# First attention: the turned outputs of six head pairs move from the ring of max banks to the ring of score banks; ScalarE copies them out, GpSimd multiplies by the inverted row sums

## The chip, the cores and the metric

The kernel runs on the 8 cores of one Trainium2 chip. Its time is the device time of the slowest core in microseconds (us); lower is better. Each core has TensorE (matrix products, PE), VectorE (DVE), ScalarE (ACT), GpSimd (POOL) and SyncE (SP, which only issues DMAs here). Every engine works through its own queue in order, and engines wait for each other on semaphores. PSUM, where TensorE writes, is read by VectorE and ScalarE; GpSimd works on SBUF.

## The reference, cut to what matters

The program is two residual blocks of attention and a gated feed-forward. The change touches the first attention alone, which is this, for 4 batches of 1024 rows, 16 heads of 8 columns:

```python
qkv = (x @ w_qkv).reshape(B, L, 3, H, Dh)          # x is layer-normalised, L = 1024, H = 16, Dh = 8
attn = jnp.einsum('bhid,bhjd->bhij', q, k) * scale
attn = attn + phi_bias(L)[None, None]
attn = jax.nn.softmax(attn, axis=-1)
out = jnp.einsum('bhij,bhjd->bhid', attn, v)
out = out.transpose(0, 2, 1, 3).reshape(B, L, D) @ w_proj + b_proj
```

A core's share in this part is eight pairs of heads of one batch (NPAIR = 8).

## The kernel before, in words

`attend_a` runs eight pairs of heads, each in 16 steps (STEPS): two halves of 512 queries times eight blocks of 128 keys. Step numbers below are those within a pair, 0 to 15; g counts steps over all pairs. The order on every engine is written out by hand.

**TensorE** does in each step g: two score products (`score`, L1085) into the ring of three score banks `aa_psS`, interleaved with two products for the row maxima (`max_score`, L1093) of 14 steps later, into one of two double banks `aa_psM`; then the products with the values (`values`, L1155) of four steps earlier, into `aa_psO`. In step 4 the values are left out, and step 5 does two lots, because `aa_psO` must first be copied out. At the end of steps 4 and 12 it turns the finished maxima (`turn_max`, L1123), which also takes a use of the score ring. At the end of step 7 `turn_out` (L1130) turns the output of the pair before: four products of 36 columns each. Their result takes one use of the `aa_psM` ring in the kernel before.

**VectorE** reduces each `aa_psM` buffer to maxima (L1006), and after every eighth takes the smaller of two negated maxima (`most_of`, L1017). After the reduction of step 7 it does `normalize` for the pair before: the reciprocal of the row sums out of the turned output (L1024) and two multiplications by it (L1028), each 128 partitions by 64 elements.

**ScalarE** does two exponentials per step (L992), the copy of the turned maxima (L981), and after step 3 the copy of `aa_psO` to `aa_oT` (`take_out`, L973).

**GpSimd** multiplies the blocks near the diagonal (L940) in steps 0 to 3 and 12 to 15, multiplies `aa_oT` by a constant in step 4 (L945), makes the null values of the second attention in step 7 (L1296), splits the normalized output in step 9 (L875, L876), and splits the maxima into three parts for `turn_max` in steps 1 and 9 (`split_max`, L925 to L931).

The waits that guard the buffers: a score bank is written when the use three before it has been read (`exp_done`), and an `aa_psM` buffer when the use two before it has been read (`use_done`). After the last pair VectorE normalizes on its own.

Of the kernel before, what the change touches and what calls it, by code (L numbers as in the profile page):

```python
# [15 lines left out]
F32 = mybir.dt.float32  # L16
F16 = mybir.dt.float16
BF16 = mybir.dt.bfloat16
ALU = mybir.AluOpType
ACT = mybir.ActivationFunctionType  # L20
# [3 lines left out]
P = 128  # L24

B, L, D = 1, 1024, 128
NT = L // P
HA, DA = 16, 8
# [14 lines left out]
VG = DA + 1  # L43
# [745 lines left out]
def attend_a(nc, t, d):  # L789
# [8 lines left out]
    NPAIR = HA // 2  # L798
    KB = NT
    STEPS = 2 * KB  # L800
# [2 lines left out]
    FIRST_TURN = 9  # L803
    TURN = 4
    OUT = 7
    LAG = 4
    RING = 8
    SPLIT = 9
# [3 lines left out]
    def events(g):  # L812

        i, at = divmod(g, STEPS)
        out = [("max", g + LEAD)] if g + LEAD < TOTAL else []
        if at == OUT and i > 0:
            out.append(("out", i - 1))
        return out

    def turn_behind(g):  # L820
        G, rest = divmod(g + TURN, KB)
        return G if rest == 0 and 0 < G < 2 * NPAIR else None
# [3 lines left out]
    number = {e: r for r, e in enumerate(uses)}  # L826

    scored = [("turn", 0)]
    for g in range(TOTAL):
        scored += [("score", g, h) for h in range(2)]  # L830
        if turn_behind(g) is not None:
            scored.append(("turn", turn_behind(g)))
    taken = {e: n for n, e in enumerate(scored)}

    def nears(g):
# [9 lines left out]
    with ExitStack() as c:  # L845
        def sb(n, s, dt): return c.enter_context(nc.sbuf_tensor(n, s, dt))
# [9 lines left out]
        mT = sb("aa_mT", [3 * NT, P], BF16)  # L856
        oT = sb("aa_oT", [P, 512], F32)
        rsum = sb("aa_rsum", [P, NT // 2, 4], F32)
        warm = sb("aa_warm", [P, 1], F32)
        psS = [ps(f"aa_psS{i}", [P, 512], F32) for i in range(3)]  # L860
        psM = [ps(f"aa_psM{i}", [P, L], F32) for i in range(2)]
# [4 lines left out]

        def buffer_of(e):
            return psM[number[e] % 2]

        def split_steps(i):  # L870

# [38 lines left out]
        @block.gpsimd  # L910
        def _(pool):
            g_ = nc.gpsimd

            def split_max(G):

                by_head = mparts[:, 0:3 * NT].rearrange("p (h s t) -> p h s t", h=2, s=3)
                parts = [by_head[:, :, part, :] for part in range(3)]
                whole, rest = (x[:].rearrange("p (h t) -> p h t", h=2) for x in (most, mrest))

                if G == 0:  # L920
                    pool.wait_ge(m_zeroed, 1)
                else:
                    pool.wait_ge(s_ready, taken["turn", G - 1] + 1)
                pool.wait_ge(m_split, 5 * G + 1)
                g_.tensor_copy(parts[0], whole).then_inc(m_split, 1)  # L925
                pool.wait_ge(m_split, 5 * G + 2)
                g_.tensor_tensor(rest, whole, parts[0], ALU.subtract).then_inc(m_split, 1)
                pool.wait_ge(m_split, 5 * G + 3)
                g_.tensor_copy(parts[1], rest).then_inc(m_split, 1)
                pool.wait_ge(m_split, 5 * G + 4)  # L930
                g_.tensor_tensor(parts[2], rest, parts[1], ALU.subtract).then_inc(m_split, 1)  # L931

            def step(g):
                i, at = divmod(g, STEPS)
                half, kb = divmod(at, KB)
                if has_near(g):
                    pool.wait_ge(exp_done, taken["score", g, 1] + 1)
                    cols = kb % 4 * P
                    p = prob[:, g % RING, :, cols:cols + P]
                    g_.tensor_tensor(p, p, near[:, kb, :].unsqueeze(1).broadcast_to([P, 2, P]), ALU.mult)\  # L940
                      .then_inc(near_done, 1)
                if at == LAG and i > 0:

                    pool.wait_ge(oT_copied, i)
                    g_.tensor_tensor(oT[:], oT[:], t["aa_back"][:], ALU.mult).then_inc(oT_ready, 1)  # L945
                if at == NULLS_AT:
                    spread_null_values(nc, t, i)
                if at == SPLIT and 0 < i < NPAIR - 1:
                    pool.wait_ge(use_done, number["out", i - 1] + 1)
                    for n, (op, args) in enumerate(split_steps(i - 1)):  # L950
                        op(g_, *args).then_inc(o_split, 1)
                        pool.wait_ge(o_split, (i - 1) * 2 + n + 1)
                last = g + LEAD
                if (last + 1) % KB == 0 and last < TOTAL:
                    split_max(last // KB)

            split_max(0)
            null_values(nc, pool, t)
            pool.wait_ge(consts, 16 * A_CONSTS)
            for g in range(TOTAL):  # L960
                step(g)

        @block.scalar
        def _(act):
            nc.scalar.activation(warm[:], t["identf"][:, 0:1], ACT.Exp)

            def take_out(i):

                act.wait_ge(pv_done, i * STEPS + STEPS)
                if i > 0:  # L970

                    act.wait_ge(use_ready, number["out", i - 1] + 1)
                nc.scalar.activation(oT[:], psO[:], ACT.Copy).then_inc(oT_copied, 1)  # L973

            def take_turned(G):

                n = taken["turn", G]
                act.wait_ge(s_ready, n + 1)
                if G > 0:
                    act.wait_ge(m_loaded, 32 * G)  # L980
                nc.scalar.activation(mT[:], psS[n % 3][0:3 * NT, 0:P // 2].bitcast(BF16), ACT.Copy).then_inc(exp_done, 1)  # L981

            take_turned(0)
            for g in range(TOTAL):
                i, at = divmod(g, STEPS)
                for h in range(2):
                    n = taken["score", g, h]
                    act.wait_ge(s_ready, n + 1)
                    if h == 0 and g >= RING:

                        act.wait_ge(pv_done, g - RING + 1)
                    nc.scalar.activation(prob[:, g % RING, h, :], psS[n % 3][:], ACT.Exp).then_inc(exp_done, 1)  # L992
                if turn_behind(g) is not None:
                    take_turned(turn_behind(g))
                if at == LAG - 1 and i > 0:
                    take_out(i - 1)

        @block.vector
        def _(dve):
            v = nc.vector  # L1000
# [18 lines left out]

            def normalize(i):  # L1020

                o = buffer_of(("out", i))[:, 0:NT // 2 * 4 * VG].rearrange("p (c g e) -> p c g e", c=NT // 2, e=VG)
                dve.wait_ge(use_ready, number["out", i] + 1)
                v.reciprocal(rsum[:], o[:, :, :, DA]).then_inc(inverted, 1)  # L1024
                dve.wait_ge(inverted, 2 * i + 1)
                for h in range(2):
                    to = t["o_a"][:, :, i * 2 + h, :].rearrange("p (c f) e -> p f c e", f=2)
                    s = v.tensor_tensor(to, o[:, :, 2 * h:2 * h + 2, 0:DA].rearrange("p c f e -> p f c e"),  # L1028
                                        rsum[:, :, 2 * h:2 * h + 2].rearrange("p c f -> p f c").unsqueeze(3)
                                        .broadcast_to([P, 2, NT // 2, DA]), ALU.mult)  # L1030
                    s.then_inc(use_done if h else inverted, 1)
                dve.wait_ge(use_done, number["out", i] + 1)

# [7 lines left out]
            def take(e):  # L1041
                kind, which = e
                if kind == "max":
                    maximum(which)
                else:
                    normalize(which)
                    if which == NPAIR - 2:
                        split_output(which)
# [4 lines left out]
            for g in range(TOTAL):  # L1053
                for e in events(g):
                    take(e)
            dve.wait_ge(pv_done, TOTAL)
            dve.wait_ge(use_ready, number["out", NPAIR - 2] + 1)
            v.tensor_tensor(oT[:], psO[:], t["aa_back"][:], ALU.mult).then_inc(oT_ready, 1)
# [4 lines left out]
        def _(pe):  # L1063
            mm = nc.tensor
# [60 lines left out]
            def turn_out(i):  # L1125

                pe.wait_ge(oT_ready, i + 1)
                pe.wait_ge(use_done, number["out", i] - 1)
                for qc in range(NT // 2):
                    s = mm.matmul(buffer_of(("out", i))[:, qc * 4 * VG:(qc + 1) * 4 * VG], oT[:, qc * P:(qc + 1) * P],  # L1130
                                  t["aa_pick"][:], start=True, stop=True)
                s.then_inc(use_ready, 1)

            def values(g):

# [34 lines left out]
            for g in range(TOTAL):  # L1170
# [21 lines left out]
                for kind, which in events(g):  # L1192
                    if kind == "out":
                        turn_out(which)
            for g in range(TOTAL - LAG, TOTAL):
                values(g)
            pe.wait_ge(exp_done, len(scored))
# [1114 lines left out]
```

## Time and profile before

| | |
|---|---|
| median of 3 runs | 577.72 us (577.71 to 579.13) |
| the profiled execution's own time | 577.5 us |
| its span on the slowest core (core 1) | 575.7 us |
| spans of the eight cores | 572.2 to 575.7 us |
| granted TensorE clock, mean of each core | 0.979 to 0.985 |
| busy: PE, DVE, ACT, POOL | 535.0, 435.3, 416.6, 280.6 us |

The own time is 1.8 us more than the span: what lies around the program on the slowest core. The first attention lies at about 29 to 209 us of the span. The rows further down take one pair's period in it, from step 8 of a pair to step 8 of the next.

### The profile page before, as it was taken

How to read it: one execution, taken by the hardware profiler on the slowest of the kernel's cores; microseconds unless marked ns; L12 is line 12 of the kernel's file. 1: busy time of each engine (PE TensorE's matmuls, PEld its weight loads, DVE VectorE, ACT ScalarE, POOL GpSimd, SP SyncE). 2: the span in 40 equal slices, each digit the busy share in tenths (PEclk: the TensorE clock that was granted, in tenths of full speed). 3: DMA queues.
4: the chain of work that ended last, by engine and by line, in shares of the span. 5: the costliest groups of instructions: out<-in, count | busy, mean ns of one | idle time of the engine just before them, and what ended most of it. 6: DMA issues, size and time to landing. Idle time of an engine off the chain costs nothing. (4 is left out here: it accounts for less than half of the span.)

```text
span 575.7 us, 16583 instructions; the slowest of 8 cores (572.2 to 575.7 us)
## 1 busy us (share of the span) xinstructions
PE 535.0 (93%) x6603; PEld 339.5 (59%) x6603; DVE 435.3 (76%) x781; ACT 416.6 (72%) x827; POOL 280.6 (49%) x387
## 2 busy tenths in 40 slices
PE   3999999999999998999889999998989899999987
PEld 2433333333333345674456898895459688989864
DVE  4599999999999115159986998966986799896361
ACT  2607998898899833448855889896995488989742
POOL 5124645755664530107834566663880356656130
PEclk9999999999999999999987999998999799999999
DMA  4422112211201029004540000002144000000440
GB/s 114 153 53 65 36 17 50 68 42 44 66 3 45 3 75 330 35 1 96 129 114 18 3 3 4 4 3 65 30 122 110 2 4 4 3 4 3 146 149 19
DMA packets 30301, 32.17 MB, mean 56 GB/s; under 512 B 7309, under 2 KB 24983, under 8 KB 29599
## 3 DMA queue, kind: packets, MB, share of 16 engines
q1 hardware_dynamic: 30057, 30.91, 19.6%
q8 instruction: 54, 0.88, 0.7%
q10 hardware_dynamic: 168, 0.20, 0.2%
q14 instruction: 22, 0.18, 0.1%
HBM read 21.73 MB, written 1.84 MB: 41 GB/s over the span
## 5 line engine op out<-in xcount | busy, mean ns | idle before, releaser
L992 ACT ACTIVATE aa_prob<-aa_psS 128x512 f32<-128x512 f32 x256 | 138.8, 597 | 20.7 <-PE aa_psS L1085 17.8
L1006 DVE TENSOR_REDUCE aa_mx<-aa_psM 128x2 f32<-128x1024 f32 x128 | 148.4, 1217 | 4.7 <-PE aa_psM L1093 4.5
L1871 ACT ACTIVATE tb_hi<-b_psS 128x512 f16<-128x512 f32 x144 | 88.1, 612 | 31.2 <-PE b_psS L1765 25.8
L1923 POOL TENSOR_TENSOR tb_lo<-tb_full,tb_hi 128x512 f16<-128x512 f32 x64 | 73.9, 1157 | 71.2 <-ACT tb_full L1871 70.5
L1398 DVE TENSOR_REDUCE tb_nm<-b_psM 128x1 f32<-128x512 f32 (+7 forms) x128 | 92.0, 751 | 11.6 <-PE b_psM L1375 10.3
L1764 PE MATMUL b_psS<-tb_qa,tb_ka 128*128 128x128 f16 x576 | 89.6, 222 | 2.4 <-DMA tb_qb<-tb_turned 0.6
L1765 PE MATMUL b_psS<-tb_qb,tb_kb 94*128 94x128 f16 x576 | 89.3, 222 | 0.0
L1871 ACT ACTIVATE tb_full<-b_psS 128x512 f32<-128x512 f32 x144 | 88.3, 613 | 0.0
L1085 PE MATMUL aa_psS<-aa_q,aa_k 51*128 51x512 bf16 x256 | 80.6, 382 | 4.5 <-ACT aa_prob L992 3.6
L1093 PE MATMUL aa_psM<-aa_k,aa_q 48*128 48x512 bf16 x256 | 72.8, 382 | 0.0
L1944 DVE TENSOR_TENSOR tb_lo<-tb_full,tb_hi 128x512 f16<-128x512 f32 x80 | 56.0, 700 | 17.6 <-ACT tb_full L1871 17.1
L1799 PE MATMUL b_psO<-tb_v,tb_hi 128*128 128x65 f16 x576 | 66.5, 194 | 0.9 <-POOL tb_lo L1923 0.9
L1801 PE MATMUL b_psO<-tb_v,tb_lo 128*128 128x65 f16 x576 | 66.7, 194 | 0.0
L1800 PE MATMUL b_psO<-tb_v,tb_hi 128*128 128x64 f16 x576 | 66.4, 192 | 0.0
L940 POOL TENSOR_TENSOR aa_prob<-aa_prob,aa_near 128x256 f32<-128x256 f32 x64 | 46.5, 732 | 37.3 <-ACT aa_prob L992 37.3
L1764 PEld LDWEIGHTS b_psS<-tb_qa,tb_ka 128*128 128x128 f16 x576 | 55.7, 99 | 5.6 <-ACT tb_full L1871 3.5
L1765 PEld LDWEIGHTS b_psS<-tb_qb,tb_kb 94*128 94x128 f16 x576 | 57.1, 99 | 0.3 <-issue 0.3
L1799 PEld LDWEIGHTS b_psO<-tb_v,tb_hi 128*128 128x128 f16 x576 | 54.2, 98 | 4.5 <-ACT tb_full L1871 1.0
L1373 PE MATMUL b_psM<-tb_kc,tb_qb 91*128 91x512 f16 x192 | 51.7, 342 | 2.6 <-DVE tb_nm L1398 1.4
L1800 PEld LDWEIGHTS b_psO<-tb_v,tb_hi 128*128 128x128 f16 x576 | 53.0, 98 | 0.8 <-issue 0.3
L1801 PEld LDWEIGHTS b_psO<-tb_v,tb_lo 128*128 128x128 f16 x576 | 53.0, 97 | 0.0
L1085 PEld LDWEIGHTS aa_psS<-aa_q,aa_k 51*128 51x128 bf16 x256 | 17.1, 94 | 44.6 <-ACT aa_prob L992 37.4
(266 smaller groups left out, 1095.6 us busy)
## 6 DMA issues: line engine op xcount, KB each, us to landing
tw<-in_tw_dram SPq DMA_DIRECT2D x2, 2048.0 KB, 13.3
perm<-in_perm_dram SPq DMA_DIRECT2D x8, 256.0 KB, 2.9
tb_kb<-tb_ka SPq DMA_DIRECT2D x8, 256.0 KB, 3.8
tb_ka<-tb_ka SPq DMA_DIRECT2D x8, 256.0 KB, 3.7
tb_qa<-in_tw_dram SPq DMA_DIRECT2D x1, 2048.0 KB, 10.4
tb_ka<-in_tw_dram SPq DMA_DIRECT2D x1, 2048.0 KB, 15.7
parts<-pa_parts SPq DMA_DIRECT2D x3, 512.0 KB, 2.9
tb_qb<-tb_qa SPq DMA_DIRECT2D x6, 256.0 KB, 3.2
```

What stands on the lines that cost most here:

```text
L992: nc.scalar.activation(prob[:, g % RING, h, :], psS[n % 3][:], ACT.Exp).then_inc(exp_done, 1)
L1006: v.tensor_reduce(mx[:, part, :, tile], buffer_of(("max", u))[:].rearrange("p (h q) -> p h q", h=2), AX.X, ALU.max, negate=True).then_inc( ...
L1085: mm.matmul(psS[n % 3][:], head(k, rows[h], i * 2 + h, kb * P, (kb + 1) * P), head(q, rows[h], i * 2 + h, half * 512, half * 512 + 512), s ...
L1093: return mm.matmul(buffer_of(("max", u))[:, h * 512:h * 512 + 512], head(q, qk_rows[h], p * 2 + h, qb * P, (qb + 1) * P), head(k, qk_rows[ ...
L1398: ins = v.tensor_reduce(nm[:, q:q + 1], M[:, col:col + (q + 1) * P], AX.X, ALU.max, negate=True)
L1764: m.matmul(out, row("ka", P, n, *keys), row("qa", P, n, *queries), start=True, stop=False)
L1765: ins = m.matmul(out, row("kb", B_ROWS, n, *keys), row("qb", B_ROWS, n, *queries), start=False, stop=(q != kb))
L1799: m.matmul(out, hi[:, r, cols], v1, start=False, stop=False, skip_group_check=True)
L1800: m.matmul(out[:, 0:DB], hi[:, r, cols], v2, start=False, stop=False, skip_group_check=True)
L1801: ins = m.matmul(out, lo[:, r, cols], v1, start=False, stop=(q == kb), skip_group_check=True)
L1871: a.activation(to[:, r, :], psS[(par + u) % 2][:], ACT.Exp).then_inc(s["exp_done"], 1)
L1923: p.tensor_tensor(lo[:, r, :], full[:, r, :], hi[:, r, :], ALU.subtract).then_inc(s["lo_pool"], 1)
```

## The change

For the pairs 0 to 5 the turned output no longer takes a use of `aa_psM`. `turn_out` writes it into the next of the three score banks, at the same place of TensorE's order. ScalarE copies the 128 x 144 elements to a new SBUF tile `aa_turned`, behind the two exponentials of step 7. VectorE takes the reciprocal of the row sums from `aa_turned` after the reduction of step 8 (INVERT). GpSimd does the two multiplications in step 9, ahead of the split. Pairs 6 and 7 are normalized by VectorE as before. `take_out` no longer waits for the turned output of the pair before.

```diff
-        if at == OUT and i > 0:
+        if at == OUT and i == NPAIR - 1:
             out.append(("out", i - 1))
         return out
+    def out_behind(g):
+        i, at = divmod(g, STEPS)
+        return i - 1 if at == OUT and 0 < i < NPAIR - 1 else None
...
+        if out_behind(g) is not None:
+            scored.append(("out", out_behind(g)))
...
+        turned = sb("aa_turned", [P, NT // 2 * 4 * VG], F32)
+        def whole_of(i):
+            return 3 * min(i, NPAIR - 2) + 2 * max(i - (NPAIR - 2), 0)
...  GpSimd
                 if at == SPLIT and 0 < i < NPAIR - 1:
-                    pool.wait_ge(use_done, number["out", i - 1] + 1)
+                    pool.wait_ge(inverted, whole_of(i - 1) + 1)
+                    for h in range(2):
+                        g_.tensor_tensor(*weighed(by_column(turned), i - 1, h)).then_inc(inverted, 1)
+                    pool.wait_ge(inverted, whole_of(i))
...  ScalarE
                 act.wait_ge(pv_done, i * STEPS + STEPS)
-                if i > 0:
-                    act.wait_ge(use_ready, number["out", i - 1] + 1)
...
+                if out_behind(g) is not None:
+                    n = taken["out", out_behind(g)]
+                    act.wait_ge(s_ready, n + 1)
+                    if out_behind(g) > 0:
+                        act.wait_ge(inverted, whole_of(out_behind(g)))
+                    nc.scalar.activation(turned[:], psS[n % 3][:, 0:NT // 2 * 4 * VG], ACT.Copy).then_inc(exp_done, 1)
...  VectorE
+                i, at = divmod(g, STEPS)
+                if at == INVERT and 0 < i < NPAIR - 1:
+                    dve.wait_ge(exp_done, taken["out", i - 1] + 1)
+                    if i > 1:
+                        dve.wait_ge(inverted, whole_of(i - 1))
+                    v.reciprocal(rsum[:], by_column(turned)[:, :, :, DA]).then_inc(inverted, 1)
...  TensorE
             def turn_out(i):
                 pe.wait_ge(oT_ready, i + 1)
-                pe.wait_ge(use_done, number["out", i] - 1)
+                ringed = ("out", i) in taken
+                if ringed:
+                    n = taken["out", i]
+                    pe.wait_ge(exp_done, n - 2)
+                    to = psS[n % 3]
+                else:
+                    pe.wait_ge(use_done, number["out", i] - 1)
+                    to = buffer_of(("out", i))
```

VectorE's order around step 8 of the pairs 1 to 6, before (`aa_mx<-aa_psM` is one step's reduction, a count is one of steps in a row):

```order
L1017 TENSOR_TENSOR aa_most<-aa_mx 128x8
L1006 TENSOR_REDUCE aa_mx<-aa_psM 128x2 x6
L1024 RECIPROCAL aa_rsum<-aa_psM 128x16
L1028 TENSOR_TENSOR o<-aa_psM,aa_rsum 128x2x4x8 x2
L1006 TENSOR_REDUCE aa_mx<-aa_psM 128x2 x2
L1017 TENSOR_TENSOR aa_most<-aa_mx 128x8
```

and after the change, on the same engine at the same place:

```order
L1046 TENSOR_TENSOR aa_most<-aa_mx 128x8
L1035 TENSOR_REDUCE aa_mx<-aa_psM 128x2 x7
L1088 RECIPROCAL aa_rsum<-aa_turned 128x16
L1035 TENSOR_REDUCE aa_mx<-aa_psM 128x2
L1046 TENSOR_TENSOR aa_most<-aa_mx 128x8
```

The two multiplications have left VectorE, and the reciprocal stands between the reductions of steps 8 and 9, where it stood between those of steps 7 and 8. ScalarE's order from step 4 on, before (the 16 exponentials are those of steps 5 to 12):

```order
L973 ACTIVATE aa_oT<-aa_psO 128x512
L992 ACTIVATE aa_prob<-aa_psS 128x512 x2
L981 ACTIVATE aa_mT<-aa_psS 24x128
L992 ACTIVATE aa_prob<-aa_psS 128x512 x16
L981 ACTIVATE aa_mT<-aa_psS 24x128
```

and after, for the same steps of ScalarE:

```order
L996 ACTIVATE aa_oT<-aa_psO 128x512
L1015 ACTIVATE aa_prob<-aa_psS 128x512 x2
L1004 ACTIVATE aa_mT<-aa_psS 24x128
L1015 ACTIVATE aa_prob<-aa_psS 128x512 x6
L1023 ACTIVATE aa_turned<-aa_psS 128x144
L1015 ACTIVATE aa_prob<-aa_psS 128x512 x10
L1004 ACTIVATE aa_mT<-aa_psS 24x128
```

One copy has come in behind the exponentials of step 7. GpSimd's order in the steps 7 to 9, after the change (before, the row with `aa_turned` is not there and the rest is the same):

```order
L968 TENSOR_TENSOR aa_oT<-aa_oT,aa_back 128x512
L1338 TENSOR_SCALAR null_v<-null_split,null_diag 96x16x65
L974 TENSOR_TENSOR o<-aa_turned,aa_rsum 128x2x4x8 x2
L898 CAST opart<-o 128x8x16
L899 TENSOR_TENSOR opart<-o,opart 128x8x16
L948 CAST aa_mparts<-aa_most 128x2x4
```

The multiplications stand between the null values of step 7 and the split, and the split of the maxima is queued behind them.

## Rows read from the trace of the kernel before

**Rows 1.** The page's first part: busy us (share of the span), instructions.

```profile
PE 535.0 (93%) x6603; PEld 339.5 (59%) x6603; DVE 435.3 (76%) x781; ACT 416.6 (72%) x827; POOL 280.6 (49%) x387
```

**Rows 2.** One period, step 8 to step 8: us, then each engine's busy us.

```profile
74.75:94.86 20.11, 19.52 (x236) 7.28 (x236) 19.33 (x21) 17.98 (x35) 12.16 (x20) 1.00 0.17 33
```

**Rows 3.** VectorE in order of time: start, us, work, [idle before <- releaser].

```profile
74.86 0.26 DVE L1024 RECIPROCAL aa_rsum<-aa_psM 128x16 f32<-128x16 f32 x1 [0.31 <-PE aa_psM L1130]
75.15 0.35 DVE L1028 TENSOR_TENSOR o<-aa_psM,aa_rsum 128x64 f32<-128x64 f32 x2
75.54 2.36 DVE L1006 TENSOR_REDUCE aa_mx<-aa_psM 128x2 f32<-128x1024 f32 x2
77.93 0.17 DVE L1017 TENSOR_TENSOR aa_most<-aa_mx 128x8 f32<-128x8 f32 x1
78.02 9.13 DVE L1006 TENSOR_REDUCE aa_mx<-aa_psM 128x2 f32<-128x1024 f32 x8
...
92.30 2.36 DVE L1006 TENSOR_REDUCE aa_mx<-aa_psM 128x2 f32<-128x1024 f32 x2 [0.32 <-PE aa_psM L1093]
```

**Rows 4.** TensorE in order of time, same period; L1085 opens each step.

```profile
74.75 0.39 PE L1085 MATMUL aa_psS<-aa_q,aa_k 51*128 51x512 bf16 x1
...
74.98 0.38 PE L1085 MATMUL aa_psS<-aa_q,aa_k 51*128 51x512 bf16 x1
...
75.86 0.39 PE L1085 MATMUL aa_psS<-aa_q,aa_k 51*128 51x512 bf16 x1
...
79.19 0.39 PE L1085 MATMUL aa_psS<-aa_q,aa_k 51*128 51x512 bf16 x1
79.29 0.50 PE L1093 MATMUL aa_psM<-aa_k,aa_q 48*128 48x512 bf16 x2
...
80.40 0.23 PE L1123 MATMUL aa_psS<-identb,aa_mparts 128*128 128x128 bf16 x1
80.56 0.39 PE L1085 MATMUL aa_psS<-aa_q,aa_k 51*128 51x512 bf16 x1
...
89.81 0.39 PE L1085 MATMUL aa_psS<-aa_q,aa_k 51*128 51x512 bf16 x1 [0.49 <-ACT aa_prob L992]
...
91.62 0.39 PE L1085 MATMUL aa_psS<-aa_q,aa_k 51*128 51x512 bf16 x1
...
93.84 1.08 PE L1130 MATMUL aa_psM<-aa_pick,aa_oT 128*128 128x36 f32 x8
94.86 0.39 PE L1085 MATMUL aa_psS<-aa_q,aa_k 51*128 51x512 bf16 x1
```

**Rows 5.** Waits of 74.75 to 194 us: waiter, releaser, us, times, longest.

```profile
DVE aa_rsum L1024 <- PE aa_psM L1130: 1.8, 6, 0.3
DVE aa_mx L1006 <- PE aa_psM L1093: 1.6, 5, 0.3
```

**Rows 6.** ScalarE in order of time, same period.

```profile
80.66 0.27 ACT L981 ACTIVATE aa_mT<-aa_psS 24x128 bf16<-24x128 bf16 x1
...
88.66 0.61 ACT L973 ACTIVATE aa_oT<-aa_psO 128x512 f32<-128x512 f32 x1
89.13 1.11 ACT L992 ACTIVATE aa_prob<-aa_psS 128x512 f32<-128x512 f32 x2
...
92.04 2.20 ACT L992 ACTIVATE aa_prob<-aa_psS 128x512 f32<-128x512 f32 x4 [0.72 <-PE aa_psS L1085]
95.28 1.09 ACT L992 ACTIVATE aa_prob<-aa_psS 128x512 f32<-128x512 f32 x2 [1.04 <-PE aa_psS L1085]
```

**Rows 7.** GpSimd in order of time, same period.

```profile
75.57 0.29 POOL L875 CAST opart<-o 128x128 f16<-128x128 f32 x1 [1.69 <-DVE o L1028]
75.95 0.43 POOL L876 TENSOR_TENSOR opart<-o,opart 128x128 f16<-128x128 f32 x1
78.26 0.19 POOL L925 CAST aa_mparts<-aa_most 128x8 bf16<-128x8 f32 x1 [1.89 <-DVE aa_most L1017]
...
79.19 0.20 POOL L931 TENSOR_TENSOR aa_mparts<-aa_mrest,aa_mparts 128x8 bf16<-128x8 f32 x1
```

More of the change, by code:

```diff
@@ L805, in attend_a @@
     OUT = 7
+    INVERT = 8
     LAG = 4
@@ L868, in buffer_of, with weighed, by_column @@
             return psM[number[e] % 2]
+        def whole_of(i):
+            return 3 * min(i, NPAIR - 2) + 2 * max(i - (NPAIR - 2), 0)
+        def weighed(o, i, h):
+            to = t["o_a"][:, :, i * 2 + h, :].rearrange("p (c f) e -> p f c e", f=2)
+            return (to, o[:, :, 2 * h:2 * h + 2, 0:DA].rearrange("p c f e -> p f c e"),
+                    rsum[:, :, 2 * h:2 * h + 2].rearrange("p c f -> p f c").unsqueeze(3)
+                    .broadcast_to([P, 2, NT // 2, DA]), ALU.mult)
+        def by_column(x):
+            return x[:, 0:NT // 2 * 4 * VG].rearrange("p (c g e) -> p c g e", c=NT // 2, e=VG)
         def split_steps(i):
@@ L1020, in normalize @@
             def normalize(i):
-                o = buffer_of(("out", i))[:, 0:NT // 2 * 4 * VG].rearrange("p (c g e) -> p c g e", c=NT // 2, e=VG)
+                o = by_column(buffer_of(("out", i)))
                 dve.wait_ge(use_ready, number["out", i] + 1)
+                dve.wait_ge(inverted, whole_of(i))
                 v.reciprocal(rsum[:], o[:, :, :, DA]).then_inc(inverted, 1)
-                dve.wait_ge(inverted, 2 * i + 1)
+                dve.wait_ge(inverted, whole_of(i) + 1)
                 for h in range(2):
[L1027 to L1030, printed above, removed]
+                    s = v.tensor_tensor(*weighed(o, i, h))
                     s.then_inc(use_done if h else inverted, 1)
@@ L1127, in turn_out @@
                 pe.wait_ge(oT_ready, i + 1)
-                pe.wait_ge(use_done, number["out", i] - 1)
+                ringed = ("out", i) in taken
[6 more added lines that the diff above has]
+                    to = buffer_of(("out", i))
                 for qc in range(NT // 2):
-                    s = mm.matmul(buffer_of(("out", i))[:, qc * 4 * VG:(qc + 1) * 4 * VG], oT[:, qc * P:(qc + 1) * P],
+                    s = mm.matmul(to[:, qc * 4 * VG:(qc + 1) * 4 * VG], oT[:, qc * P:(qc + 1) * P],
                                   t["aa_pick"][:], start=True, stop=True)
-                s.then_inc(use_ready, 1)
+                s.then_inc(s_ready if ringed else use_ready, 1)
             def values(g):
@@ L1194, in _ @@
                         turn_out(which)
+                if out_behind(g) is not None:
+                    turn_out(out_behind(g))
             for g in range(TOTAL - LAG, TOTAL):
```

## The prediction

> **What bounds the kernel now.** I read the busy shares first, then one period of a pair, then the three engines in it in order of time. Over the whole span TensorE is the busiest engine, 535.0 us or 93% [rows 1]. In the first attention the picture is closer. One pair takes 20.11 us from step 8 to step 8, and in it TensorE is busy 19.52 us, VectorE 19.33, ScalarE 17.98 and GpSimd 12.16 [rows 2]. These sums invite a quick answer, that VectorE is nearly full and anything taken from it shortens the period. The order of events has to say whether that holds, because a span on ScalarE or VectorE overlaps the next one and so counts more than it occupies.
>
> TensorE's plain step is 1.11 us (74.75 to 75.86). Sixteen of them are 17.76. The rest of the period, 2.35 us, is in a few places [rows 4]: the turning of the output takes 1.02 us (93.84 to 94.86); step 12 takes 1.37 instead of 1.11 (79.19 to 80.56), which is the turning of the maxima and a late start of the max product, 79.29 for 79.19; steps 4 and 5, with the turning, the two lots of values and a stall of 0.49 us released by ScalarE, hold the rest, some 1.07. That stall has no part of the normalization in it: ScalarE copies the output at 88.66 and reaches the next exponential at 89.13 [rows 6].
>
> VectorE's side [rows 3]: it waits 0.31 us for the turned output, takes the reciprocal at 74.86 and the two products at 75.15, and begins the reduction of step 8 at 75.54. Back to back two reductions start 2.36 - 1.22 = 1.14 us apart, where 1.22 is one reduction (9.13 us for eight gives seven distances of 1.13 and the last one's 1.22). So the reduction of step 9 starts at 75.54 + 1.14 = 76.68. From 78.02 it runs eight without a gap, 1.13 apart, a shade slower than TensorE's 1.11. That is why TensorE has to wait in step 12: the reduction of step 10 began at 78.02 and ended at 79.24, and the max product that wants its buffer starts at 79.29, 0.10 late. Later VectorE is ahead again: at 92.30 it has been idle 0.32 us for TensorE. The wait for the turned output comes six times in the stretch of 74.75 to 194 us, 1.8 us in all, that for a max product five times, 1.6 us [rows 5]: every pair repeats the pattern.
>
> So TensorE's own stream makes the period, and VectorE adds the 0.10 us of step 12 and whatever shifts the reductions of steps 9 to 12.
>
> **The change part by part.** It acts on six periods.
>
> *TensorE.* The same four products stand at the same place. They now want the score bank that was read three uses earlier, by the second exponential of step 6. The four exponentials of steps 6 and 7 start at 92.04 and take 2.20 us [rows 6], so the second ends near 92.04 + 0.53 + 0.60 = 93.17, ahead of 93.84. The score of step 8 now wants the first exponential of step 7, the third of that row, which ends at 92.04 + 1.06 + 0.60 = 93.70, ahead of 94.86. Cost: nothing, by 0.67 and 1.16 us of cover.
>
> *The `aa_psM` buffer.* The max product of step 8 no longer has the turned output ahead of it in the ring. It wasn't held: step 8 starts right behind `turn_out`, at 94.86. Gain on TensorE: nothing.
>
> *VectorE, what goes.* The idle 0.31, the reciprocal and both products, from about 74.55 to 75.54, are 0.99 us. But the reduction of step 8 needs its own max products, and these are behind `turn_out` in TensorE's order. The shortest way from a step's start to its reduction is 92.30 - 91.62 = 0.68 us [rows 3, 4]. So the reduction of step 8 can start at 74.75 + 0.68 = 75.43, where it started at 75.54. Of the 0.99 us only 0.11 is a gain; the rest becomes idle time.
>
> *VectorE, what comes.* The reciprocal goes in between the reductions of steps 8 and 9. It reads SBUF, which no reciprocal in these rows does. Call what it adds c. Below, c = 0 would be a fully overlapped one. A small SBUF operation, `most_of`, lets the next reduction start 0.09 us after its own start (77.93 to 78.02). Above, the overlap of 0.08 is lost, and there are two gaps of 0.04 and the 0.26 us it took from PSUM: c = 0.42. I take 0.15, nearer to the small operation, since its input has long been there: the copy is over before 95.6 (below), and the reduction of step 8 ends at 96.7. The reduction of step 9 then starts at 75.43 + 1.14 + c against 76.68, a shift of c - 0.11: between -0.11 and +0.31, and 0.04 us with my value.
>
> *Where the shift goes.* The max product of step 12 already waits for VectorE, and from there the reductions at 1.13 against steps of 1.11 leave VectorE no time to catch up. So the shift passes to TensorE nearly whole, once a period. Downward it ends at -0.10, when that wait is gone. Six periods: -0.6 to +1.9 us, and +0.24 with my value.
>
> *ScalarE.* The copy of 128 x 144 from PSUM has as neighbours 0.27 us for 24 x 128 and 0.61 for 128 x 512, which occupies 89.13 - 88.66 = 0.47 [rows 6]. It can start when `turn_out` is done, at 94.96, 0.10 after step 8 begins, as the reciprocal did after 74.75. ScalarE is idle there: the exponential of step 8 starts at 95.28 after 1.04 us of waiting. A copy of 0.3 us ends at 95.26. With 0.47 the exponential starts at 95.43, 0.15 late, and ends at 96.03; the score that wants its bank is the second of step 9, at 94.86 + 1.11 + 0.23 = 96.20 (0.23 from 74.75 and 74.98 [rows 4]). Cost: nothing, and behind it ScalarE has room. Without the idle 1.04 us it would cost up to 0.47 a pair.
>
> *GpSimd.* The products of 128 x 64 lie between 0.20 us for 8 columns and 0.43 for 128 [rows 7]; on the line between, 0.31 each. The reciprocal is done near 76.9; two products, 0.62, then the split that takes 75.57 to 76.38, 0.81, and small gaps: about 78.5. Behind it is the split of the maxima, which began at 78.26 and ended at 79.39, so it ends near 79.7. TensorE turns the maxima at 80.40 [rows 4]. Cover left: about 0.7 us. Before, the split of the maxima waited 1.89 us for VectorE.
>
> The Trainium skill, "GPSIMD Engine Reference", section "Engine selection", speaks against this part: elementwise work belongs on VectorE, and GpSimd is about twice as slow for two inputs. By that page the two products would take about 2 x 0.35 = 0.70 us, an estimate from VectorE's 0.35 us for both. The sum would be the same by the rule and by the row, since 0.08 us more than my 0.62 is inside GpSimd's cover.
>
> The same skill, "VectorE: DVE Perf Modes", section on the TRN2 errata, gives VectorE 58 fixed cycles from SBUF and 120 from PSUM at 0.96 GHz. By that the reciprocal would be 0.06 us shorter than from PSUM and the upper end 0.4 us lower, an estimate from that page.
>
> *Sum:* 577.5 (the profiled execution) + 0.2 = 577.7. The median of the three runs is 0.2 above that execution, so 577.9 on the median's scale.
>
> **The rivals.**
>
> *VectorE is the bound, and the change pays in full.* For it speak 19.33 us busy of 20.11, and eight reductions without a gap. It would give 0.99 - 0.15 = 0.84 us a pair, 5.0 in all: 572.9 on the median's scale. Against it: the time is freed while VectorE has nothing to reduce, since TensorE is in `turn_out` for 1.02 us, and VectorE is idle again at 92.30. It needs TensorE to have a shorter step than the 1.11 that I read. 10%.
>
> *The reciprocal costs its whole length, on the other side.* In place of a wait between steps 7 and 8 there is an operation between two reductions that TensorE waits for. With c = 0.42 the shift is 0.31 a pair, 1.9 in all: 579.6. It is slower than before by more than 0.3% (1.7 us) only from c = 0.40 on, as 0.29 a pair is needed. For it: `most_of` breaks the row of reductions in the same manner. Against it: `most_of` waits for the reduction ahead of it and the reciprocal doesn't. 6%.
>
> *GpSimd is late for the turning of the maxima.* The 0.7 us of cover is gone if each product takes 0.66 us or more, 0.35 above my value; every 0.1 us more per product then costs 1.2 us over six pairs, so 0.80 each gives +1.7: 579.6. No row of GpSimd is near that for so few elements. 3%.
>
> *ScalarE's copy holds up the scores.* It must occupy over 0.64 us before the second score of step 9 waits. At 0.3 us above that it costs 0.3 x 6 = 1.8: 579.7. The copy of 512 columns occupies 0.47. 3%.
>
> **How the numbers follow.** My forecast, no change beyond 0.3%, has 78%: the whole span of the unknown c up to 0.40 lies within it. 0.3% or 1.7 us is about what a measurement of this kernel can tell from no change; its three runs lie 1.4 us apart. The range has the two ends of the shift, 577.7 - 0.6 = 577.1 and 577.7 + 1.9 = 579.6, and 0.5 below and 0.2 above for the median's scatter: 576.6 to 579.8. The first rival stays outside with 10%, and about half of the two last. Faster: 10%. Slower: 6 + 3 + 3 = 12%.
>
> **What the profile after would show.** The distance from one `turn_out` to the next stays at 20.1, within 0.3. VectorE's busy time in a period falls by about 0.45, and its idle time before the reduction of step 8 is about 0.9 us, released by TensorE. That reduction starts 0.68 us after its step. The reciprocal is shorter than 0.26 us, and the next reduction starts 0.1 to 0.2 us after it. The late max product of step 12 is still there, or has moved to step 11. ScalarE's copy starts about 0.1 us after step 8 opens, and the exponentials of step 8 are at most 0.15 late. GpSimd's two products take about 0.3 us each and the turning of the maxima waits for nobody. I'd be wrong if steps 9 to 15 took clearly less than 1.11 us each, or if a wait for GpSimd or the copy appeared on TensorE.

## The result and the profile after

The changed kernel takes 579.95 us (median of 22 runs), the kernel before 578.64 in the same sessions. The ratio is 1.0021, with a 95% interval of 1.0012 to 1.0029: slower by 1.2 us (0.7 to 1.7). That is inside the 0.3% that I had called no change, but the interval lies wholly above zero, and 579.95 is just above my range (576.6 to 579.8). In some executions one die of the chip shows a lower granted clock and takes some per cent longer; the ratios here are of the other executions, and where a timing had too few of them for a ratio I read the trace of a core whose granted clock was 1.00 in the first attention.

The page's first part after the change, which answers to [rows 1]:

```profile
PE 541.0 (94%) x6603; PEld 343.0 (59%) x6603; DVE 433.7 (75%) x769; ACT 419.8 (73%) x833; POOL 282.7 (49%) x399
```

Twelve instructions have gone from VectorE, 6 have come to ScalarE, 12 to GpSimd. TensorE's 6.0 us more are mostly not the change's: the cores 0 to 3 of the same execution show 533.1 to 535.5 us, while core 5, whose row this is, got a mean clock of 0.968 where the slowest core before had 0.982. It was lower behind the first attention (0.95 for 0.98 at 209 to 300 us); inside it both had 1.00. The slowest core is now core 5, so times of the span differ from those of before by an offset; I compare distances. One period, step 8 to step 8, as in [rows 2] (us, then the busy us of PE, PEld, DVE, ACT, POOL):

```profile
72.41:92.77 20.36, 19.77 (x237) 7.20 (x236) 19.09 (x19) 18.39 (x36) 12.74 (x22) 1.00 0.15 29
```

The period has grown from 20.11 to 20.36 us though VectorE is busy less. The reciprocal comes every 20.36 us from 74.22 to 176.03, six times; 6 x 0.25 = 1.5 us is the measured loss within its interval. The whole stretch from the first score product to the last says the same. Before and after (count: shortest/median/longest in ns, first and last start in us):

```profile
L1085 PE MATMUL aa_psS<-aa_q,aa_k x256: 376/386/387, 45.4 to 203.2; 51*128 51x512 bf16 x128
L1118 PE MATMUL aa_psS<-aa_q,aa_k x256: 376/386/387, 43.1 to 202.4; 51*128 51x512 bf16 x128
```

That is 157.8 us before and 159.3 after. All eight cores have it: 157.7 or 157.8 before, 159.3 or 159.4 after. So the loss lies in the first attention. VectorE in order of time, as in [rows 3]:

```profile
73.08 1.23 DVE L1035 TENSOR_REDUCE aa_mx<-aa_psM 128x2 f32<-128x1024 f32 x1 [0.88 <-PE aa_psM L1126]
74.22 0.24 DVE L1088 RECIPROCAL aa_rsum<-aa_turned 128x16 f32<-128x16 f32 x1
74.38 1.16 DVE L1035 TENSOR_REDUCE aa_mx<-aa_psM 128x2 f32<-128x1024 f32 x1
75.58 0.43 DVE L1046 TENSOR_TENSOR aa_most<-aa_mx 128x8 f32<-128x8 f32 x1
75.92 9.13 DVE L1035 TENSOR_REDUCE aa_mx<-aa_psM 128x2 f32<-128x1024 f32 x8
85.09 0.17 DVE L1046 TENSOR_TENSOR aa_most<-aa_mx 128x8 f32<-128x8 f32 x1
...
90.20 2.36 DVE L1035 TENSOR_REDUCE aa_mx<-aa_psM 128x2 f32<-128x1024 f32 x2 [0.32 <-PE aa_psM L1126]
```

The row to look at is the fourth. `most_of` after step 9 takes 0.43 us. Before it took 0.17, and after step 1 it still does (85.09). It is the same instruction with the same 8 columns. GpSimd at that time, as in [rows 7]:

```profile
74.55 0.57 POOL L974 TENSOR_TENSOR o<-aa_turned,aa_rsum 128x64 f32<-128x64 f32 x2 [3.02 <-DVE aa_rsum L1088]
75.18 0.29 POOL L898 CAST opart<-o 128x128 f16<-128x128 f32 x1
75.55 0.43 POOL L899 TENSOR_TENSOR opart<-o,opart 128x128 f16<-128x128 f32 x1
```

The last of the split runs from 75.55 to 75.98. `most_of` starts at 75.58, behind it, and ends at 76.01, right behind its end. In the kernel before GpSimd was idle then: its split was over at 76.38 and `most_of` came at 77.93 [rows 3, 7]. TensorE pays for it in step 12, as in [rows 4]:

```profile
76.83 0.39 PE L1118 MATMUL aa_psS<-aa_q,aa_k 51*128 51x512 bf16 x1
77.19 0.39 PE L1126 MATMUL aa_psM<-aa_k,aa_q 48*128 48x512 bf16 x2
...
78.46 0.39 PE L1118 MATMUL aa_psS<-aa_q,aa_k 51*128 51x512 bf16 x1
...
91.75 1.08 PE L1170 MATMUL aa_psS<-aa_pick,aa_oT 128*128 128x36 f32 x8
92.77 0.39 PE L1118 MATMUL aa_psS<-aa_q,aa_k 51*128 51x512 bf16 x1
```

The max product is 0.36 us late (0.10 before) and the step takes 1.63 us (1.37 before). The turning of the output is as it was, 1.02 us. ScalarE's copy fits into its gap, as in [rows 6]:

```profile
92.87 0.29 ACT L1023 ACTIVATE aa_turned<-aa_psS 128x144 f32<-128x144 f32 x1 [0.72 <-PE aa_psS L1170]
93.19 5.03 ACT L1015 ACTIVATE aa_prob<-aa_psS 128x512 f32<-128x512 f32 x9
```

### The profile page after: what moved, and what is told of

Its sections match the earlier page's. It is cut to its first block and busy times, and to the rows that moved or that the text cites. A ratio compares the mean times of both kernels' runs of the same rounds, so it can differ in the third digit from the quotient of the medians.

```text
span 577.6 us, 16589 instructions; the slowest of 8 cores (573.0 to 577.6 us)
## 1 busy us (share of the span) xinstructions
PE 541.0 (94%) x6603; PEld 343.0 (59%) x6603; DVE 433.7 (75%) x769; ACT 419.8 (73%) x833; POOL 282.7 (49%) x399
## 5 line engine op out<-in xcount | busy, mean ns | idle before, releaser
L1415 PE MATMUL b_psM<-tb_kc,tb_qb 91*128 91x512 f16 x192 | 53.5, 353 | 3.3 <-DMA tb_kc<-tb_ka 1.8
```

## The theory and its rivals

**Theory A.** `most_of` reads two SBUF tensors, GpSimd's split reads SBUF too, and VectorE's instruction stands still until GpSimd's is over. The change has put the two beside each other. The Trainium skill, "SBUF — State Buffer", section "Who interferes with whom", states it as a lock on a shared pair of ports: a VectorE instruction with two SBUF inputs contends with a GpSimd instruction that reads SBUF, not with one that only writes, and the later one waits for the whole of the other. The trace agrees so far: 0.43 us, and an end 0.03 us behind GpSimd's.

**Rival B.** The reciprocal between two reductions is the cost, as my prediction had it for the slower side. **Rival C.** The turned output in the score ring, or ScalarE's copy, holds TensorE up.

In what follows, the line numbers in rows are those of each kernel. "The stretch" is the time from the first score product to the last, 157.8 us before and 159.3 after.

## Experiment 1: the reciprocal where VectorE is idle

```diff
-    INVERT = 8
+    INVERT = 7
```

> The changed kernel with one number different: the reciprocal of the turned row sums comes after the reduction of step 7, where VectorE has been seen idle 0.88 us, instead of after that of step 8. GpSimd's products and split then run about 1.1 us earlier and are over before most_of. Theory A (most_of, which reads two SBUF tensors, waits for GpSimd's split): most_of after step 9 is back to 0.17 us in all pairs; the reciprocal also leaves the row of reductions, so the late max product of step 12 falls from 0.36 us to about 0; a period falls from 20.36 to about 20.0 us, six of them: 2.1 us less than the changed kernel, ratio to the kernel before 0.999 (0.6 us less). Rival B (the reciprocal between two reductions is what costs, most_of's length is by chance): the same direction, so this run alone doesn't tell A from B; B has the same 20.0. Rival C (the turned output in the score ring or ScalarE's copy delays TensorE): the period stays at 20.3 and the ratio at 1.002.

The first timing gave no ratio. The second:

> The changed kernel with the reciprocal after the reduction of step 7, timed again, since the first timing lay mostly in disturbed runs. Its traces then had most_of at 0.17 us and a period of 20.04 us against 20.11 before. Theory A and rival B: ratio to the kernel before 0.999 (6 x 0.07 = 0.4 us less). Rival C: 1.002.

The ratio to the kernel before is 0.9991 (0.9973 to 1.0010). VectorE in the second run, around steps 7 to 9 and 1:

```profile
73.93 0.25 DVE L1088 RECIPROCAL aa_rsum<-aa_turned 128x16 f32<-128x16 f32 x1 [0.63 <-ACT aa_turned L1023]
74.18 2.36 DVE L1035 TENSOR_REDUCE aa_mx<-aa_psM 128x2 f32<-128x1024 f32 x2
76.57 0.17 DVE L1046 TENSOR_TENSOR aa_most<-aa_mx 128x8 f32<-128x8 f32 x1
...
85.82 0.23 DVE L1046 TENSOR_TENSOR aa_most<-aa_mx 128x8 f32<-128x8 f32 x1
...
93.97 0.25 DVE L1088 RECIPROCAL aa_rsum<-aa_turned 128x16 f32<-128x16 f32 x1 [0.63 <-ACT aa_turned L1023]
```

The period is 93.97 - 73.93 = 20.04 us, 0.07 less than before, and the stretch is 157.4 us. Rival C is out: the ring and the copy are still there. A and B aren't told apart. The row at 85.82 is a second, smaller case of A. The whole stream is a little earlier here, and `most_of` of step 1 has slid under a GpSimd product:

```profile
85.30 0.73 POOL L963 TENSOR_TENSOR aa_prob<-aa_prob,aa_near 128x256 f32<-128x256 f32 x1 [0.37 <-ACT aa_prob L1015]
```

It ends at 86.03, `most_of` at 86.05. In the changed kernel `most_of` at 85.09 began 0.12 us ahead of the end of the same product (84.48 to 85.21) and ended 0.05 us behind it with its plain 0.17 us, so nothing showed.

## Experiment 2: GpSimd's work one step later

```diff
-    SPLIT = 9
+    SPLIT = 10
```

> The changed kernel with GpSimd's two products and the split moved from step 9 to step 10, behind the split of the maxima. The reciprocal stays between the reductions of steps 8 and 9. Theory A (most_of waits for GpSimd's split): most_of after step 9 takes 0.17 us again, the late max product of step 12 falls from 0.36 to about 0.15 us, a period to about 20.15 us, the ratio to the kernel before about 1.0004. Rival B (the reciprocal costs it): nothing changes, period 20.36, ratio 1.002. Rival C (score ring or ScalarE's copy): nothing changes.

```profile
75.64 0.24 DVE L1088 RECIPROCAL aa_rsum<-aa_turned 128x16 f32<-128x16 f32 x1
75.80 1.16 DVE L1035 TENSOR_REDUCE aa_mx<-aa_psM 128x2 f32<-128x1024 f32 x1
77.00 0.17 DVE L1046 TENSOR_TENSOR aa_most<-aa_mx 128x8 f32<-128x8 f32 x1
...
95.75 0.24 DVE L1088 RECIPROCAL aa_rsum<-aa_turned 128x16 f32<-128x16 f32 x1
```

This is VectorE of that kernel. The reciprocal is where the change put it, `most_of` is back to 0.17, and the period is 20.11 us. The max product of step 12 is 0.10 us late again (78.26 and 78.36), and the stretch is 157.8 us, as before the change. That speaks against rival B, which had all of it unchanged. The ratio, 1.0018 (0.9987 to 1.0048), decides nothing. A second timing gave no ratio, and its trace shows the same lengths:

> The changed kernel with GpSimd's products and split in step 10, timed again for the same reason. Its trace had most_of at 0.17 us and a period of 20.11 us. Theory A: ratio to the kernel before 1.000, within 0.001. Rival B and rival C (score ring or ScalarE's copy): ratio 1.002.

## Experiment 3: the same places, one SBUF input

```diff
-                v.tensor_tensor(most[:].rearrange("p (h t) -> p h t", h=2), mx[:, 0, :, tiles], mx[:, 1, :, tiles],
-                                ALU.min).then_inc(m_split, 1)
+                v.tensor_reduce(most[:].rearrange("p (h t) -> p h t", h=2),
+                                mx[:, :, :, tiles].rearrange("p a h t -> p h t a"), AX.X,
+                                ALU.min).then_inc(m_split, 1)
```

> The changed kernel, order and places as they are, but most_of takes the smaller of the two negated maxima by one reduction over a rearranged view of one tile (one SBUF input) instead of by a product of two SBUF inputs. GpSimd's split still runs at that time. Theory A in its narrow form (only an instruction with two SBUF inputs waits for GpSimd): most_of after step 9 takes 0.17 to 0.20 us though the split runs beside it, the late max product falls from 0.36 to about 0.15 us, ratio to the kernel before about 1.0005. Theory A in a wide form (any SBUF reading of VectorE waits for GpSimd): most_of still takes 0.43 us and the ratio is 1.002. Rival B (the reciprocal): ratio 1.002 with most_of at any length.

> The changed kernel with most_of as one reduction over one SBUF input, timed again, since the first timing lay mostly in disturbed runs. In the undisturbed cores of its first trace most_of took 0.17 us beside GpSimd's split and the period was 20.11 us, as in the kernel before. Theory A: ratio to the kernel before 1.000, within 0.001. Rival B (the reciprocal between the reductions is the cost): ratio 1.002.

> The changed kernel with most_of as one reduction over one SBUF input, timed once more for a usable interval; the traces so far have most_of at 0.17 us beside GpSimd's split and a period of 20.11 us. Theory A: the loss is gone, ratio to the kernel before 1.000 within 0.001. Rival B (the reciprocal) or a cost outside the period that no trace has shown so far: 1.002.

None of the three timings gave a ratio, so the loss in the total was not seen to vanish. In the traces it is gone. VectorE in the second run, then GpSimd in the same, then the stretch:

```profile
75.50 0.24 DVE L1089 RECIPROCAL aa_rsum<-aa_turned 128x16 f32<-128x16 f32 x1
75.66 1.16 DVE L1035 TENSOR_REDUCE aa_mx<-aa_psM 128x2 f32<-128x1024 f32 x1
76.86 0.17 DVE L1046 TENSOR_REDUCE aa_most<-aa_mx 128x8 f32<-128x16 f32 x1
...
95.61 0.24 DVE L1089 RECIPROCAL aa_rsum<-aa_turned 128x16 f32<-128x16 f32 x1
```

```profile
76.83 0.43 POOL L899 TENSOR_TENSOR opart<-o,opart 128x128 f16<-128x128 f32 x1
```

```profile
L1119 PE MATMUL aa_psS<-aa_q,aa_k x256: 376/386/387, 44.4 to 202.1; 51*128 51x512 bf16 x128
```

GpSimd's product starts 0.03 us ahead of `most_of` and covers it whole, as in the changed kernel. With one SBUF input `most_of` takes 0.17 us, and the period is 20.11. The stretch is 157.7 us, and 157.7 or 157.8 on all twelve cores of the three traces that had a clock of 1.00 in it. So neither the time nor the place of the reciprocal costs anything.

The edit changes the operation as well as the number of inputs. The trace of the kernel before holds both cases with the operation unchanged, in the second attention, beside one product of GpSimd that reads SBUF. VectorE with one input from PSUM and one from SBUF, then with two from SBUF; GpSimd; and VectorE's second instruction again where GpSimd's earlier work was over when it began:

```profile
387.16 0.42 DVE L1416 TENSOR_TENSOR tb_o<-b_psO,tb_rsum 128x256 f32<-128x256 f32 x1
387.78 0.91 DVE L1944 TENSOR_TENSOR tb_lo<-tb_full,tb_hi 128x512 f16<-128x512 f32 x1 [0.20 <-ACT tb_full L1871]
386.98 1.16 POOL L1923 TENSOR_TENSOR tb_lo<-tb_full,tb_hi 128x512 f16<-128x512 f32 x1
334.90 0.68 DVE L1944 TENSOR_TENSOR tb_lo<-tb_full,tb_hi 128x512 f16<-128x512 f32 x1
```

The first takes its usual 0.42 us wholly beside GpSimd's product. The second takes 0.91 for 0.68, and ends 0.55 us behind GpSimd's end. So the second SBUF input makes the difference, not the operation. The cost was also to be seen in the kernel before: an early `most_of`, at 48.50, took 0.24 us and ended 0.02 behind a GpSimd product.

## Experiment 4: the wait put into the kernel before

Nothing of the change is in these kernels. GpSimd gets one more instruction behind the split of pairs 0 to 5, into a tile that nobody reads:

```diff
                         pool.wait_ge(o_split, (i - 1) * 2 + n + 1)
+                    flat = near[:].rearrange("p t e -> p (t e)")[:, 0:704]
+                    g_.tensor_tensor(idle[:, 0:704], flat, flat, ALU.mult)
```

> The kernel before, with one product of two SBUF inputs added on GpSimd behind the split of pairs 0 to 5, of 128 x 704 elements into a tile that nobody reads (about 1.75 us, so it lies over the time of most_of after step 9). No reciprocal is moved and the ring is as before. Theory A: most_of takes about 0.17 + 0.2 to 0.3 us in these pairs, ending when GpSimd's product ends; the max product of step 12 is late by 0.3 to 0.4 us instead of 0.10; the period rises from 20.11 to about 20.35 us, ratio 1.002 to 1.003. Rival B (the reciprocal) and rival C (score ring, ScalarE's copy): most_of stays at 0.17 us, ratio 1.000.

This missed its aim: the product took 1.36 us where I had estimated 1.75, and ended at 75.01, 0.12 us before `most_of`, which stayed at 0.17, with a period of 20.11 and no ratio. With 1024 columns:

> The kernel before with one product of two SBUF inputs added on GpSimd behind the split of pairs 0 to 5, now of 128 x 1024 elements (the one of 704 lasted 1.36 us and ended 0.12 us ahead of most_of). By that row it lasts about 1.98 us and lies over the start of most_of after step 9, ending some 0.5 us behind it. The ring and the reciprocal are as before. Theory A: most_of takes 0.17 + 0.5, near 0.6 to 0.7 us, ending within 0.05 us of GpSimd's product; the max product of step 12 is then late by some 0.6 us, the period rises from 20.1 to about 20.6 us, ratio about 1.005. Rivals B (the reciprocal) and C (score ring, ScalarE's copy): most_of stays at 0.17 us, ratio 1.000.

VectorE, then GpSimd:

```profile
74.38 0.26 DVE L1027 RECIPROCAL aa_rsum<-aa_psM 128x16 f32<-128x16 f32 x1 [0.31 <-PE aa_psM L1133]
...
77.45 0.43 DVE L1020 TENSOR_TENSOR aa_most<-aa_mx 128x8 f32<-128x8 f32 x1
...
94.76 0.26 DVE L1027 RECIPROCAL aa_rsum<-aa_psM 128x16 f32<-128x16 f32 x1 [0.31 <-PE aa_psM L1133]
```

```profile
75.97 1.89 POOL L955 TENSOR_TENSOR aa_idle<-aa_near 128x1024 f32<-128x1024 f32 x1
```

GpSimd's product ends at 77.86, `most_of` at 77.88. Its start was nearer to that end than I had reckoned, so it took 0.43 and not 0.6 to 0.7 us: by chance the length it has in the changed kernel. The rest is as there too: the period is 20.38 us, the stretch 159.5, the ratio 1.0022 (1.0005 to 1.0039) against 1.0021 for the change. The loss is reproduced with neither the reciprocal moved nor the ring changed.

## Experiment 5: GpSimd writes only

```diff
                         pool.wait_ge(o_split, (i - 1) * 2 + n + 1)
+                    g_.memset(idle[:], 0.0)
```

> The kernel before with one fill of 128 x 2048 zeros on GpSimd at the same place: GpSimd writes SBUF and reads none. If it lies over the start of most_of: by theory A in its narrow form (the second input of VectorE against GpSimd's reads) most_of stays at 0.17 us. By the wide form (any GpSimd instruction on SBUF) it is longer, up to the end of the fill. Nothing moves beyond 0.3% in time either way if the fill is short.

This kernel ran once. VectorE, then GpSimd:

```profile
76.14 0.17 DVE L1019 TENSOR_TENSOR aa_most<-aa_mx 128x8 f32<-128x8 f32 x1
```

```profile
74.64 1.81 POOL L954 MEMSET aa_idle<- 128x2048 f32 x1
```

The fill runs from 74.64 to 76.45, over the whole of `most_of`, and `most_of` takes 0.17 us, in all six pairs. A GpSimd instruction that only writes doesn't hold it up, as "SBUF — State Buffer" of the Trainium skill has it in the section named above.

## Experiment 6: which engine makes the period

The kernel of experiment 1, with the turning of pairs 0 to 5 made shorter on TensorE alone. It leaves out three quarters of those outputs and has the first quarter in their place. (A version that simply dropped three of the four products gave no time, as it left part of the bank unwritten.)

```diff
-                for qc in range(NT // 2):
+                for qc in range(0 if ringed else NT // 2):
...
+                if ringed:
+                    s = mm.matmul(to[:, 0:NT // 2 * 4 * VG].rearrange("p (c e) -> p c e", c=NT // 2), oT[:, 0:P],
+                                  t["aa_pick"][:].unsqueeze(1).broadcast_to([P, NT // 2, 4 * VG]),
+                                  start=True, stop=True)
```

> The changed kernel with the reciprocal after step 7, which turns the outputs of pairs 0 to 5 by one product of 144 columns from the first quarter instead of four products of 36 columns from the four quarters, so three quarters of those outputs are replaced by the first. VectorE, ScalarE and GpSimd do the same work as before. It tells which engine makes the period. If TensorE's stream does (my reading), what the turning gets shorter, about 0.5 of its 1.02 us, is given back whole: period about 19.5 us for 20.04, ratio to the kernel before about 0.994. If VectorE does (the first rival of the prediction), the period stays near 20.0, ratio 0.999.

No ratio. TensorE and VectorE in the trace:

```profile
72.12 0.51 PE L1173 MATMUL aa_psS<-aa_pick,aa_oT 128*128 128x144 f32 x2
72.57 0.39 PE L1118 MATMUL aa_psS<-aa_q,aa_k 51*128 51x512 bf16 x1
```

```profile
73.00 0.25 DVE L1088 RECIPROCAL aa_rsum<-aa_turned 128x16 f32<-128x16 f32 x1
...
92.47 0.25 DVE L1088 RECIPROCAL aa_rsum<-aa_turned 128x16 f32<-128x16 f32 x1
```

The turning falls from 1.02 to 0.45 us, by 0.57, and the period from 20.04 to 19.47, by 0.57. With VectorE's work unchanged all of it comes back. TensorE's stream makes the period, and the prediction's first rival, by which VectorE does, is out.

## Experiment 7: both remedies

The edits of experiments 1 and 3 together.

> The changed kernel with both remedies: the reciprocal after step 7 and most_of by one SBUF input. With the reciprocal moved most_of had 0.23 us instead of 0.17 in step 1, ending 0.02 us behind GpSimd's product of the diagonal; that goes too. Theory A: all of most_of at 0.17 us, no late max product in step 12, period 20.0 us, ratio to the kernel before 0.999. Rivals B and C would have it above 1.000.

> The changed kernel with the reciprocal after step 7 and most_of over one SBUF input; the trace has a period of 20.04 us. Theory A: ratio to the kernel before 0.999 (6 x 0.07 = 0.4 us less), hardly to be told from none. Rival B or C: above 1.001.

Neither timing gave a ratio. In the trace of the first, every `most_of` is at 0.17 us and the reciprocal comes every 20.04 us (73.68 to 93.72). The 0.06 us that `most_of` won in step 1 changed nothing in the period. The stretch is 157.4 us. So the best version found has 0.07 us less per pair than the kernel before, 0.4 us in all, which no timing here could tell from none.

## Why the prediction was wrong

By its steps:

- *What bounds the kernel: right.* TensorE's stream makes the period (experiment 6), and VectorE comes in by the late max product of step 12.
- *TensorE's bank and the `aa_psM` ring: right.* The turning still takes 1.02 us, and step 8 opens right behind it.
- *What goes from VectorE: right.* Of the 0.99 us only the start of the reduction of step 8 was to be had. It is 73.08 - 72.40 = 0.68 us after its step, with 0.88 us idle before it (I had said 0.9).
- *The reciprocal: right up to the next reduction; behind it the shift was lost again.* It is c = 0.16 where I had 0.15: it starts 1.14 us after the reduction, and the next starts 0.16 after it. That reduction stands 1.98 us behind step 8, for 1.93 before, a shift of 0.05 where I had 0.04. But it takes 1.16 us where it took 1.22, and `most_of` starts 3.18 us behind step 8 in both kernels. The shift is gone by then: my 0.24 us was really nothing, as the period of 20.11 in experiments 2 and 3 shows. By the page of the Trainium skill that the prediction names, the reciprocal would be 0.06 us shorter than from PSUM; it was 0.02 (0.24 for 0.26).
- *Where the shift goes: right.* Whatever shifts the reduction of step 10 reaches TensorE whole: it starts 0.25 us later behind its step 8 than before, step 12 takes 0.26 more, and the period 0.25. But all of this shift comes from `most_of`.
- *ScalarE's copy: right.* It took 0.29 us from 0.10 after the step's start.
- *GpSimd: this step failed.* The two products took 0.57 us together and the turning of the maxima waited for nobody, as forecast. (VectorE had 0.35 for them, so GpSimd was 1.6 times as slow here, where "GPSIMD Engine Reference" of the Trainium skill has about twice.) But I had looked only for who waits for GpSimd on a semaphore. `most_of` waits for it without one. The last part of the split started 1.20 us behind step 8 before, while VectorE reduced out of PSUM; now it starts 3.15 behind, at the start of `most_of`. Of these 1.95 us GpSimd's products make 0.6, and the reciprocal, which comes a step later, 1.3. My own numbers had it: the split ending near 78.5 in the frame of before, `most_of` starting at 77.93. I set them beside TensorE's 80.40 alone. The term was missing, not mis-sized. It measures 0.26 us on `most_of`, 1.5 to 1.6 us over six pairs. None of the signs that I had named shows it, since no engine records a wait.
- *The rivals.* None of the three on the slower side came: c was 0.16, GpSimd's products took 0.57 us together and ScalarE's copy 0.29. 579.95 is near their 579.6 and 579.7 by chance. "The whole span of the unknown c lies within 0.3%" was true of c, but the range had nothing for an operation that gets longer beside another.

Two things together took the time out of the range, and neither would have alone. The kernel before had a median of 578.64 over the 22 runs against 577.72 in the three I had, 0.9 us more; the loss is 1.3 us between the medians. 577.72 + 0.92 + 1.31 = 579.95. With the wait alone it would have been 579.0, with the higher base alone 578.6, both inside. That the time fell outside is thus partly luck; that the mechanism was missed is not.

What stays open: no timing shows the loss in the total gone once the wait alone is taken away. That it is the whole of the loss rests on the stretch (157.8, 159.3 and, without the wait, 157.7 us), on 1.5 us against 1.2 (0.7 to 1.7), and on experiment 4. The record has no clocks of the kernel before in the sessions of the 22 runs, so how much the lower clock behind the first attention adds to the 1.2 or takes from it isn't known.

## What to carry to other kernels

When work moves to GpSimd, lay its new times beside VectorE's instructions that read two SBUF tensors, also where no semaphore joins them. In these kernels such an instruction waited for the end of a GpSimd instruction that reads SBUF, and its row simply got longer, with no idle time and no releaser shown. So look in the trace of the kernel before for rows of one instruction with different lengths: `most_of` had 0.17 and 0.24 us there. Work taken off an engine while that engine has nothing to do brings nothing: 0.99 us of VectorE's time went and 0.11 could be used. A small combination of two halves of one tile can be written as a reduction over one input, which didn't wait.

## What the runs showed of the hardware

- `most_of`, with two SBUF inputs, ended 0.02 to 0.03 us behind the end of a reading instruction of GpSimd: it took 0.43 us for 0.17 in two kernels, 0.23 and 0.24 in two others. With one SBUF input, or with GpSimd only writing, it took 0.17.
- A larger one (128 x 512, 0.68 us alone) ended 0.55 us behind GpSimd's. From these an estimate: the first 0.13 to 0.14 us (0.68 - 0.55 and 0.17 - 0.03) run beside GpSimd, and only the rest waits, so the whole wait that "SBUF — State Buffer" of the Trainium skill states comes out 0.13 us short here. `most_of` at 85.09, with 0.12 us of GpSimd's product left, took 0.17 as ever.
- With one input from PSUM and one from SBUF, a `TENSOR_TENSOR` of VectorE kept its 0.42 us beside a reading GpSimd.
- GpSimd waits for VectorE in the same manner. In the kernel before, a product of 8 columns (L1909) took 0.20 us in three places with nothing beside it, and 0.70 where VectorE's L1944 had begun 0.05 us ahead of it:

```profile
334.95 0.70 POOL L1909 TENSOR_TENSOR tb_rest<-tb_nm,tb_turn 128x8 f32<-128x8 f32 x1
```

- GpSimd's product of two SBUF inputs with the same source took 1.36 us for 704 columns and 1.89 for 1024.
- VectorE's reciprocal of 128 x 16 took 0.24 us from SBUF and 0.26 from PSUM, and the next reduction could start 0.16 us after its start.
